# A transformer layer on eight cores: the weight-scale scan and half of the quantization move from attention to the layer norm and the projections

### Which function is being tuned?

```python
xn = _layernorm(x)                         # x: (8, 2048, 2048)
q, k, v = xn @ wq.T + bq, xn @ wk.T + bk, xn @ wv.T + bv
q, k = apply_rope(q), apply_rope(k)        # 32 heads of 64
attn = softmax(where(causal, q @ k.T / 8, -inf))
s = (attn @ v) @ wo.T + bo

def _quantize(w):                          # to -1, 0, 1
    gamma = jnp.mean(jnp.abs(w))           # over the whole matrix
    return jnp.clip(jnp.round(w / (gamma + EPS)), -1.0, 1.0)

x1 = xn @ _quantize(w1).T                  # w1, w2: (5632, 2048)
x2 = xn @ _quantize(w2).T
g = silu((sigmoid(x1) * x2) @ _quantize(w3).T)   # w3: (2048, 5632)
out = x + s * g
```

### What was edited?

Fourteen gamma jobs are emitted after each of the 16 layer norm tiles, and the other 48 after the first and the second of the 12 column groups of the projections. Behind the third group the thresholds are formed with two small matmuls for each matrix in place of the way through HBM. After each of the other nine groups ten quantize jobs are emitted. The tail in attention holds the other 86 quantize jobs, the repack jobs and the w3 jobs, 8 after every 12 tasks, and 3 after a row tile of the output projection. The float32 loads of these jobs are issued by ScalarE's queue instead of GpSimd's. In the FFN the two gate tiles sgb and x2b have one buffer each instead of two.

```diff
@@ -261,15 +259,12 @@
                 return
             src, cw = gamma_jobs[gj_i]
             b = gj_i % 2
-            tl = P.dma("sw", gch[b][:, 0:cw], src, waits=[t_gred[b]])
+            tl = P.dma("sq", gch[b][:, 0:cw], src, waits=[t_gred[b]])
             t_gred[b] = P.emit("dve", (lambda bb, cc, ww: lambda e: e.tensor_reduce(
                 gacc[:, cc:cc + 1], gch[bb][:, 0:ww], AX.X, ALU.add,
                 apply_absolute_value=True))(b, gj_i, cw), waits=[tl])
             t_gam_last = t_gred[b]
             gj_i += 1
-            for m_ in range(3):
-                if gj_i == gbnd[m_]:
-                    t_gam_m[m_] = t_gam_last
 
     NHALF = max(1, DT // 8)
@@ -340,46 +335,41 @@
         t_xnt_w[lt] = P.dma("sw", xdst, xsrc, waits=[t_ev])
         t_xnt_ready[lt] = P.tok("dve")
         t_ln_last[:] = [t_xc, t_sq]
-
-    p2sc = nc.alloc_sbuf_tensor_at("p2sc", [1, 384], F32,
-                                   offset=B_OFF + B_SZ - 2 * GW * 4 - 2048)
-    ones1 = nc.alloc_sbuf_tensor_at("ones1", [1, 128], F32,
-                                    offset=B_OFF + B_SZ - 2 * GW * 4 - 512)
+        emit_gamma_some(14)
+
+    es2p = contextlib.ExitStack()
     t_thv = []
-    p2_state = {"ones": None, "rd": None, "bc": None}
...
+    def emit_p2():
+        pg = PSUM("pg", [1, 1], F32, es2p)
+        pb2 = PSUM("pb2", [128, 1], F32, es2p)
+        t_pg_free = None
+        t_pb2_free = None
+        t_csl = None
+        for mi, (rows, width) in enumerate(((H, D), (H, D), (D, H))):
+            c0 = 0 if mi == 0 else gbnd[mi - 1]
+            c1 = gbnd[mi]
+            t_csl = P.emit("dve", (lambda a0, a1, m: lambda e: e.tensor_reduce(
+                gacc[:, NGJ + m:NGJ + m + 1], gacc[:, a0:a1], AX.X, ALU.add))(
+                    c0, c1, mi), waits=[t_gam_last, t_csl])
+            t_pg = P.emit("pe", (lambda m: lambda e: e.matmul(
+                pg[:, :], gacc[:, NGJ + m:NGJ + m + 1], ones_cf[:, :],
+                start=True, stop=True))(mi),
+                waits=[t_csl, t_ones3, t_pg_free])
+            t_th = P.emit("dve", (lambda m, ne: lambda e: e.tensor_scalar(
+                th_t[0:1, m:m + 1], pg[:, :], 0.5 / ne, 0.5e-8, ALU.mult, ALU.add))(
+                    mi, rows * width), waits=[t_pg])
+            t_pg_free = t_th
+            t_pb = P.emit("pe", (lambda m: lambda e: e.matmul(
+                pb2[:, :], ones_rf[:, :], th_t[0:1, m:m + 1],
+                start=True, stop=True))(mi), waits=[t_th, t_ones2, t_pb2_free])
+            t_tv = P.emit("dve", (lambda m: lambda e: e.tensor_copy(
+                thv[:, m:m + 1], pb2[:, :]))(mi), waits=[t_pb])
+            t_pb2_free = t_tv
+            t_nv = P.emit("dve", (lambda m: lambda e: e.tensor_scalar_mul(
+                nthv[:, m:m + 1], thv[:, m:m + 1], -1.0))(mi), waits=[t_tv])
+            t_thv.append((t_tv, t_nv))
+        es2p.close()
...
-                t_dch_load[db_] = P.dma("sw", dch[db_][:, 0:QW], src_,
+                t_dch_load[db_] = P.dma("sq", dch[db_][:, 0:QW], src_,
...
+    p2_done = [False]
...
             t_wXT_free[wb] = t_last_mm
             t_bias[bsl] = t_last_mm
-            pass
+            gi = "qkv".index(mat) * OC + oc
+            if gi < 2:
+                emit_gamma_some(30)
+            elif gi == 2:
+                emit_gamma_some(10 ** 9)
+                emit_p2()
+                p2_done[0] = True
+            else:
+                emit_quant_some(10)
...
-                tl = P.dma("sw", w3ch[:, :], w3.ap()[idx:idx + 128, cc0:cc0 + H // 4],
+                tl = P.dma("sq", w3ch[:, :], w3.ap()[idx:idx + 128, cc0:cc0 + H // 4],
...
-    p2m_done = [False, False, False]
-
     def emit_tail(k):
         left = k
         while left > 0:
-            for mi in range(3):
-                if not p2m_done[mi] and gj_i >= gbnd[mi]:
-                    emit_p2_m(mi)
-                    p2m_done[mi] = True
             if gj_i < len(gamma_jobs):
-                emit_gamma_some(1)
-                left -= 1
-                if (left > 0 and qj_i < len(quant_jobs)
-                        and p2m_done[quant_jobs[qj_i][0]]):
-                    emit_quant_some(1)
-                    left -= 1
-                continue
-            if qj_i < len(quant_jobs):
-                if not p2m_done[quant_jobs[qj_i][0]]:
-                    return
+                emit_gamma_some(min(left, len(gamma_jobs) - gj_i))
+                left = 0
+            elif not p2_done[0]:
+                emit_p2()
+                p2_done[0] = True
+            elif qj_i < len(quant_jobs):
                 n0 = qj_i
                 emit_quant_some(left)
                 left -= qj_i - n0
-                continue
-            if rp_i < len(repack_jobs):
+            elif rp_i < len(repack_jobs):
                 n0 = rp_i
                 emit_repack_some(left)
                 left -= rp_i - n0
-                continue
-            if w3_i < len(w3jobs):
-                if not p2m_done[2]:
-                    return
+            elif w3_i < len(w3jobs):
                 n0 = w3_i
                 emit_w3_some(left)
                 left -= w3_i - n0
-                continue
-            return
+            else:
+                return
...
             emit_ctx(gi - 2)
         job_tick += 1
         if job_tick % 12 == 0:
-            emit_tail(12)
+            emit_tail(8)
...
                          stile[pb5][:, :], waits=[t_se])
             t_stile_free[pb5] = t_sw
             t_s_done = t_sw
-            emit_tail(4)
+            emit_tail(3)
         t_woT_free[wb] = t_last
         t_bsl5 = t_last
     t_s_done = P.qtok("sq")
     t_p5_pe = P.tok("pe")
     t_p5_dve = P.tok("dve")
-    while (gj_i < len(gamma_jobs) or not all(p2m_done)
-           or qj_i < len(quant_jobs) or rp_i < len(repack_jobs)):
+    while qj_i < len(quant_jobs) or rp_i < len(repack_jobs):
         emit_tail(8)
...
-    sgb = [RC.take("sgb0", [128, 256], BF16), RC.take("sgb1", [128, 256], BF16)]
-    x2b = [RC.take("x2b0", [128, 256], BF16), RC.take("x2b1", [128, 256], BF16)]
+    sgb = RC.take("sgb", [128, 256], BF16)
+    x2b = RC.take("x2b", [128, 256], BF16)
...
                         t_sg = P.emit("act", (lambda pp, ss: lambda e: e.activation(
-                            sgb[ss][:, :], pp[:, ss * 256:ss * 256 + 256], AF.Sigmoid,
-                            scale=0.5))(pa, sub), waits=[t_l1, t_sgb_free[sub]])
+                            sgb[:, :], pp[:, ss * 256:ss * 256 + 256], AF.Sigmoid,
+                            scale=0.5))(pa, sub), waits=[t_l1, t_sgb_free])
                         t_x2 = P.emit("dve", (lambda pp, ss: lambda e: e.tensor_scalar_mul(
-                            x2b[ss][:, :], pp[:, ss * 256:ss * 256 + 256], 0.5))(pc, sub),
-                            waits=[t_l2, t_x2b_free[sub]])
+                            x2b[:, :], pp[:, ss * 256:ss * 256 + 256], 0.5))(pc, sub),
+                            waits=[t_l2, t_x2b_free])
...
```

More of the change, by code:

```diff
@@ L164, in build_nc @@
     xnT_sc = nc.dram_tensor("xnT_sc", [D, L], BF16, kind=KI)
-    hbm_p2 = nc.dram_tensor("hbm_p2", [6, 128], F32, kind="Internal")
     q_sc = nc.dram_tensor("q_sc", [L, D], BF16, kind=KI)
@@ L191, in build_nc @@
                + 8192 + 4096 + 512,
-               3 * DT * 512 + 3072,
+               3 * DT * 512 + 2048,
                2 * HT * 512 + 7680)
@@ L254, in build_nc @@
     t_gam_last = None
-    t_gam_m = [None, None, None]
     def emit_gamma_some(k):
@@ L1005, in build_nc @@
         t_p62_free = [None, None]
-        t_sgb_free = [None, None]
-        t_x2b_free = [None, None]
+        t_sgb_free = None
+        t_x2b_free = None
         t_hid_done = None
@@ L1068, in build_nc @@
                                  ht_ * 1024 + ls_ * 512 + ss * 256 + 256],
-                            sgb[ss][:, :], x2b[ss][:, :]))(ht, ls, sub),
+                            sgb[:, :], x2b[:, :]))(ht, ls, sub),
                             waits=[t_sg, t_x2, t_hid_free,
@@ L1073, in build_nc @@
                                     else None)])
-                        t_sgb_free[sub] = t_hd
-                        t_x2b_free[sub] = t_hd
+                        t_sgb_free = t_hd
+                        t_x2b_free = t_hd
                         t_hid_done = t_hd
-                    t_p61_free[lsp] = t_sgb_free[1]
-                    t_p62_free[lsp] = t_x2b_free[1]
+                    t_p61_free[lsp] = t_sgb_free
+                    t_p62_free[lsp] = t_x2b_free
             t_w12_free[b1] = t_l1
@@ L1167, in build_nc @@
         pend_ost[0] = None
-    P.emit("po", lambda e: e.nop(),
-           waits=P.qtok("sw") + P.qtok("sq") + P.qtok("sy"))
+    P.emit("po", lambda e: e.nop(), waits=P.qtok("sw") + P.qtok("sq"))
     with nc.allow_low_precision(reason="bf16 transposes and bf16 staging by design"), \
```

### What does the profiler show before the change?

How to read it: one execution, slowest core, us unless ns; L and a number is a source line. 1 busy time by engine, 2 the same in 40 slices (tenths; PEclk the granted TensorE clock), 3 DMA queues, 4 the chain that set the end, 5 groups by cost and what they waited for, 6 DMA issues and landing times.

```text
span 8382.3 us, 50714 instructions; the slowest of 8 cores (8319.9 to 8382.3 us)
## 1 busy us (share of the span) xinstructions
PE 4234.3 (51%) x15491; PEld 1489.0 (18%) x15748; DVE 2535.7 (30%) x3599; ACT 1344.0 (16%) x1656; POOL 1053.6 (13%) x1724
## 2 busy tenths in 40 slices
PE   0138998332323232332336011216589996799966
PEld 0013333000000000000001000001234443344433
DVE  0245642443433443444444023324011111111111
ACT  0012210211222222222223012213000000000000
POOL 0015630001111111111111111001100001100011
PEclk9868998555555555555555555555799998899988
DMA  9622221333333333233326753235532223322232
GB/s 112 103 84 68 60 48 32 96 104 96 93 105 93 100 94 102 92 101 102 110 85 166 186 145 103 78 99 141 132 100 71 81 75 106 92 81 71 85 106 76
DMA packets 737804, 811.38 MB, mean 97 GB/s; under 512 B 508288, under 2 KB 578304, under 8 KB 734464
## 3 DMA queue, kind: packets, MB, share of 16 engines
q0 software_dynamic: 131904, 499.23, 21.2%
q1 hardware_dynamic: 596416, 300.49, 14.9%
q10 hardware_dynamic: 9216, 8.39, 0.3%
HBM read 533.24 MB, written 222.30 MB: 90 GB/s over the span
## 4 chain that ended last, share of the span: by engine, by line
PE 37%; DMA 27%; DVE 17%; issue 9%; SPq 4%; ACT 3%; POOL 2%; another core or an unknown queue 1%; DVEq 0%; POOLq 0%; ACTq 0%
DMA gch<-w 11%; PE p L1107 7%; PE p L1038 7%; PE p L1050 7%; PE psc L861 4%; PE pqkv L495 4%; DVE rcs L867 4%; DMA w3ch<-w 4%; SPq L97 4%; PE psS L821 3%; DVE q2c L444 2%; PE ps L937 2%; DMA rpb<-w3q 2%; DVE rtmp L523 2%; DVE q2c L439 2%
## 5 line engine op out<-in xcount | busy, mean ns | idle before, releaser
L861 PE MATMUL psc<-expb,VBUF 128*65 128x512 bf16 x1280 | 674.9, 630 | 1713.0 <-ACT expb L829 1042.0
L829 ACT ACTIVATE expb<-psS,negm 128x1024 bf16<-128x1024 f32 x640 | 705.8, 1112 | 1463.7 <-PE psS L821 1463.7
L869 PE MATMUL psbc<-rcs,ones 1*64 1x512 bf16 x128 | 76.8, 600 | 1375.5 <-DVE rcs L867 1375.5
L495 PE MATMUL pqkv<-wXT,XNT 128*128 128x512 bf16 x3006 | 726.8, 397 | 28.1 <-DVE XNT L334 18.5
L1107 PE MATMUL p<-w3b,HIDT 128*128 128x512 bf16 x2760 | 623.5, 387 | 222.6 <-DMA w3b<-w3qT 219.6
L821 PE MATMUL psS<-qtb,ktb 64*128 64x512 bf16 x1280 | 659.3, 617 | 16.6 <-DMA ktb<-k_sc 16.6
L1038 PE MATMUL p<-XNT,w12b 128*128 128x512 bf16 x2760 | 636.6, 381 | 60.7 <-issue 31.3
L265 DVE TENSOR_REDUCE gacc<-gch 128x1 f32<-128x1024 f32 (+1 forms) x272 | 321.8, 1186 | 1070.0 <-DMA gch<-w 1069.7
L1050 PE MATMUL p<-XNT,w12b 128*128 128x512 bf16 x2759 | 632.2, 379 | 4.1 <-DMA w12b<-w2qT 1.1
L861 PEld LDWEIGHTS psc<-expb,VBUF 128*65 128x65 bf16 x1280 | 120.2, 144 | 2254.9 <-issue 2254.9
L867 DVE RECIPROCAL rcs<-psc 1x512 bf16<-1x512 f32 x128 | 429.4, 3355 | 250.5 <-PE psc L861 249.2
(11 more groups left out here) (110 smaller groups left out, 3157.5 us busy)
## 6 DMA issues: line engine op xcount, KB each, us to landing
gch<-w POOLq DMA_DIRECT2D x256, 512.0 KB, 4.7
dch<-w POOLq DMA_DIRECT2D x176, 512.0 KB, 5.6
w3ch<-w POOLq DMA_DIRECT2D x64, 704.0 KB, 5.1
w3b<-w3qT SPq DMA_DIRECT2D x16, 2816.0 KB, 16.2
w1q<-q2c POOLq DMA_DIRECT2D x88, 256.0 KB, 2.4
w2q<-q2c POOLq DMA_DIRECT2D x88, 256.0 KB, 2.4
w1qT<-rpb POOLq DMA_DIRECT2D x32, 704.0 KB, 7.1
w2qT<-rpb POOLq DMA_DIRECT2D x32, 704.0 KB, 6.7
```

The costliest lines, as they stand in the source:

```text
L495: P.emit("pe", (lambda pp, dtt, ltt, wbb: lambda e: e.matmul(pp[:, :], XNT[:, dtt * L + ltt * 128:dtt * L + ltt * 128 + 128], wXT[wbb][:, ...
L829: t_exp = P.emit("act", (lambda ps_, ex_, gl, nn: lambda e: e.activation(ex_[:, 0:gl * 512], ps_[:, 0:gl * 512], AF.Exp, bias=negm[:, nn:n ...
L861: t_cm = P.emit("pe", (lambda vs, ex_, jj, st, sp: lambda e: e.matmul(psc[:, :], vs, ex_[:, jj * 512:(jj + 1) * 512], start=st, stop=sp))( ...
```

### How long did it take before?

| what | before |
|---|---|
| time, median of 3 runs (lowest to highest) | 8412.72 us (8386.97 to 8476.87) |
| the profiled execution: its time, its span on the slowest core | 8383.85 us, 8382.3 us |
| TensorE matmul busy | 4234.3 us (51%) |
| VectorE busy | 2535.7 us (30%) |
| ScalarE busy | 1344.0 us (16%) |
| GpSimd busy | 1053.6 us (13%) |
| attention, from the first score (about 1434 us) to about 5700 us | 4266 us |

### What did the forecast say?

The prediction took the change as in-order work moved between two stages, a difference of two large prices: 8413 us, less 1220 in attention, plus 1310 in front, about 8500 us, range 8100 to 8850.

### Did it help?

New time over old: 0.9474, so faster.

The changed kernel takes 8033.86 us (median of 9 runs, 7922.82 to 8194.34) against 8446.68 us before (10 runs): a ratio of 0.9474, 95% interval 0.94 to 0.9547. It is faster by about 5%, where 8500 us was forecast. In some executions of every kernel here one die is granted a lower clock and runs longer, so each ratio is taken from executions without that, and all rows are from cores of a die at the higher clock. For the changed kernel that is core 6, with a span of 7885.1 us against 8382.3 before.

The account below looks back on a forecast made before the run.

Parts of the forecast that it names:

- The front grows by 1310 us: Stages before attention: 224 gamma jobs add 694 us, 48 more 150 less 30, 90 quantize jobs 300, clock 150, contention 50.
- The 50 us for contention with the weight casts: Front, before attention: contention of the moved jobs with the casts was put at 50 us.
- Three PSUM tiles hide 20 us of each burst of quantize jobs: Projections: 90 quantize jobs give 477 us less some 20 us per burst covered by three PSUM tiles, so 300.
- TensorE's high clock is partly lost in the projections: Projections: stalls of 30 to 90 us between TensorE's groups may cost the high clock part of the time, estimated 150 us.
- Attention loses 272 gamma and 90 quantize jobs, 1320 us: Attention: removing 272 gamma jobs at 3.1 us (843) and 90 quantize jobs at 5.3 (477) saves 1320 us together.
- The repack and w3 transposes take back 100 us: Attention: repack and w3 transposes, some now overlapping the output projection, fall inside attention and reduce its gain by about 100 us.
- The output projection: Some repack and w3 transposes overlapping this stage move into attention; counted in the loss of about 100 us, without its own price.
- The single gate buffers in the FFN cost nothing: FFN: nothing visible is lost, as TensorE works some 6 us, 16 matmuls of 381 ns, for each gate tile.

### Why was the prediction wrong?

The forecast was 8500 us, slower by 1%, from about 1310 us more in front of attention against about 1220 us given back by it. The measured time is 5.3% lower than before, below the range of 8100 to 8850 us.

**The main cause is the order of loads and stores in GpSimd's queue, which the forecast did not price.** Before, the float32 loads of the weight jobs were issued by GpSimd in order with stores that wait for VectorE's result of the job before, or for DMA transposes. ScalarE and VectorE, in order themselves, then stood at the next job until its load had landed, and attention stood with them. The change issues these loads from ScalarE's queue, past the stores. With that alone, and every job in its old place, the kernel took 0.9448 of the time before (interval 0.9425 to 0.9471), as much as the whole change (0.9474). With the loads left on GpSimd's queue and only put ahead of the stores it took 0.9202 (0.8979 to 0.9424), with gamma and quantize loads that landed no sooner (5.9 and 5.7 us, against 4.7 and 5.6 before). So the gain does not need a queue that lands data sooner.

In spans of one core, the change took 497 us off 8382. The loads moved alone took off 483, and the jobs moved alone, with their loads back on GpSimd's queue, 171. The two overlap and do not add up.

Why moving the jobs did not matter once the loads were moved can be read by stage: next to the kernel that had only its loads moved, the changed one spends 1194 us more before attention (2608 against 1414) and 1123 less in it (2844 against 3967), and 90 less in the output projection. The places trade evenly.

Term by term, from the traces. The clean price of attention is 3.04 us a task: 203 tasks in 618 us at its end in the changed kernel, with no weight job left.

- *The front grows by 1310 us.* Measured 1172, about right, by errors that cancel. The 224 gamma jobs in the layer norm stretched it from 320 to 796 us, 2.1 us a job instead of 3.1. The projections behind it grew by 695 us instead of 570. With the loads back on GpSimd's queue the layer norm took 940 us, 2.8 a job, and the front grew by 1313: the forecast fits the queue from which its prices were read. The 50 us for contention with the weight casts at the start show in no run by themselves.
- *Three PSUM tiles hide 20 us of each burst of quantize jobs.* They did not. The load of the next group's bias is on GpSimd's queue behind the stores of the burst, and the matmul that adds the bias waits for it, 56 to 69 us in each of the eight groups that follow a burst. From the changed kernel, the group of that matmul on the page (busy, mean ns; idle before and releaser), and one such wait in the timeline of PE:

```profile
L491 PE MATMUL pqkv<-bias_sl,ones_r 1*128 1x512 bf16 x192 | 75.9, 395 | 567.4 <-DMA bias_sl<-bk 273.2
```

```profile
2228.41 0.58 PE L491 MATMUL pqkv<-bias_sl,ones_r 1*128 1x512 bf16 x1 [59.32 <-DMA bias_sl<-bv]
```

- *TensorE's high clock is partly lost in the projections.* It was: the granted clock fell from 0.93 to 0.74 of full speed in that stretch, a mixture of the 2.4 and 1.2 GHz levels, with waits of some 60 us between groups of matmuls. What this cost was not measured by itself; the forecast put it at 150 us.
- *Attention loses 272 gamma and 90 quantize jobs, 1320 us.* Before, the stretch up to the last gamma job cost 2976 - 458 x 3.04 = 1584 us beyond its 458 tasks. The changed kernel's quantize stretch costs 798 - 132 x 3.04 = 397. The gain is 1187, so this term was a little high. Part of what these jobs had cost was the queue: in their old places, the stretch in which the two kinds alternate fell from 2389 us to 2200 with the loads moved, and to 1885 with the loads ahead of the stores.
- *The repack and w3 transposes take back 100 us.* This is the step that failed, in its sign: it counted the transposes that move into attention and left out what the same jobs made attention wait. From the end of the gamma and quantize jobs to the last w3 job that quantizes, attention before cost 1251 - 118 x 3.04 = 892 us beyond its own work, and after 1090 - 192 x 3.04 = 506, a gain of 386. About half of it is those w3 jobs, and half a long standstill of attention at the first of them. The w3 jobs cost 532 us beyond 60 tasks before and 351 beyond 91 after. With only the w3 loads moved to ScalarE's queue they cost 345, and with the jobs in the new places and the loads on GpSimd's queue 528: this half is the queue. The standstill, from one exp (ScalarE's exponential, one for each task) to the next, fell from 342 to 151 us. That half is not the queue alone, for with the loads moved and the old 12 jobs after every 12 tasks it stayed near 300, and with the new 8 and the old queue it was 191. At 8 after every 12 tasks more of the repack transposes run beside attention, which kept its clean rate meanwhile: 96 tasks in 290 us. That the rate is the reason was not tried by itself. With the loads back on GpSimd's queue the whole term was still a gain, of 178 us, so its sign was wrong without the queue too.
- *The output projection* was counted within that loss. It gained 90 us. Before, the last w3 transposes run until 6008 us, into this stage, on the SyncE queue that also loads its weights; after, they end at 4834, before it. TensorE waited 22.8 us for these weights instead of 110.3.
- *The single gate buffers in the FFN cost nothing.* Right: 2132 and 2131 us.

The front came out 138 us better than forecast, the gamma and quantize term 133 us worse, repack and w3 486 better and the output projection 90. Together 581 us, nearly the whole distance between the forecast of +90 and the measured -497 of the two profiles.

The Trainium skill, in "DMA: Bandwidth & Descriptors", section "Issuing engines are not separate DMA queues", says that starting DMAs from several engines only saves the time the sequencer takes to initiate them, usually small. Here the issue itself was small, 0.53 us, but GpSimd's wait in front of it took 7 to 9 us, and moving the loads to another engine gave 5.5%: more than the small saving that the Trainium skill names there. The Trainium skill's section "Rules for kernel authors", in "DMA: Bandwidth & Descriptors" too, advises issuing a DMA early and waiting on it late; the run that issued each load ahead of the store before it agrees, at 0.9202.

### What carries over to other kernels?

When a diff changes the engine that issues a DMA, write down what stood ahead of it on the old queue and what each of those waits for; a load behind a store that waits for compute loses its prefetch, and the loss is then paid by every in-order engine that stands at the load. A price read from jobs on one queue need not hold on another. Before moving such jobs to another stage, try issuing the next load ahead of the last store where they are. And take a stage's clean price from a stretch with no side work in it, not from busy time, before splitting a mixed stretch into prices.

### What was not expected of the hardware?

With all these loads on ScalarE's queue and the jobs in their old places, gamma and quantize jobs in turn, the quantize stores, still on GpSimd's queue, landed in 5.0 and 4.5 us (w1, w2) instead of 2.4, and VectorE waited for them. Its waits in the stretch where the two kinds of jobs alternate, in the kernel before, with the loads on ScalarE's queue, and with all on GpSimd's queue but the loads ahead of the stores:

```profile
DVE gacc L265 <- DMA gch<-w: 901.6, 147, 8.4
```

```profile
DVE q2c L439 <- DMA w1q<-q2c: 315.0, 73, 7.3
DVE q2c L439 <- DMA w2q<-q2c: 307.6, 72, 5.5
...
DVE gacc L265 <- DMA gch<-w: 64.7, 22, 6.5
```

```profile
DVE gacc L272 <- DMA gch<-w: 291.8, 116, 9.2
...
DVE q2c L448 <- DMA w2q<-q2c: 54.5, 34, 3.4
DVE q2c L448 <- DMA w1q<-q2c: 40.7, 33, 3.0
```

These waits sum to 902, 687 and 387 us, and the stretch took 2389, 2200 and 1885: ScalarE's queue ended the wait for loads and brought one for stores. In the last run the stores landed in 2.9 and 2.4 us. In the changed kernel, with its loads on ScalarE's queue too but the two kinds of jobs apart, they landed in 2.9 and 2.8. Why they land later in the one case was not tried.

DMA transposes beside attention cost it nothing here as long as no engine of attention waited for them: with DMA busy 0.97 of the time at 221 GB/s, 96 tasks took 290 us, 3.02 us each, against 3.04 with no job at all.
